# Two pairs of PSUM banks in turn for the own-part product between two graph layers

## The edit

In the second layer's preparation (L = 1) the own-part products of even chunks go to banks 4 and 5 and those of odd chunks to banks 6 and 7. A product therefore waits for the eviction of the chunk two before it (`own_ok` of c - 1) and not for that of the chunk before. VectorE evicts from the pair in turn. The second layer's first dense product, which writes bank 4, gets a wait for the first nine evictions. The first layer's preparation (L = 0) stays as it was.

```diff
+        def own_bank(L, c):
+            return 4 if L and c % 2 == 0 else 6
+
...
             def own_product(L, c):
                 S = PS_[L]
                 pe.wait_ge(S["t_ok"], c + 1)
-                if c:
-                    pe.wait_ge(S["own_ok"], c)
+                if c > L:
+                    pe.wait_ge(S["own_ok"], c - L)
                 of = chunk(c) if L else tslot[:, c % 2, :]
                 for h in range(2):
-                    last = t.matmul(ps[:, 6 + h, 0:HALF], wr[L][:, :], of[:, h * HALF:(h + 1) * HALF],
+                    last = t.matmul(ps[:, own_bank(L, c) + h, 0:HALF], wr[L][:, :], of[:, h * HALF:(h + 1) * HALF],
                                     start=True, stop=True)
                 last.then_inc(S["own"], 1)
...
                 k0, k1 = (k * HI * HALVES // SU for k in (part, part + 1))
                 if k0 == 0:
                     pe.wait_ge(AS[1]["added"], q + 1)
+                    if q == 0:
+                        pe.wait_ge(PS_[1]["own_ok"], NC - 1)
...
                 dve.wait_ge(S["own"], c + 1)
-                v.tensor_scalar(chunk(c).rearrange("p (h n) -> p h n", h=2), ps[:, 6:8, 0:HALF], bc[1][:, 0:1], None,
-                                ALU.add).then_inc(S["own_ok"], 1)
+                at = own_bank(1, c)
+                v.tensor_scalar(chunk(c).rearrange("p (h n) -> p h n", h=2), ps[:, at:at + 2, 0:HALF], bc[1][:, 0:1],
+                                None, ALU.add).then_inc(S["own_ok"], 1)
```

## What the kernel has to compute

```python
def _sage_conv(x, src, dst, W_l, W_r, b):
    msg = x[src]
    agg = jax.ops.segment_sum(msg, dst, num_segments=N_NODES)
    cnt = jax.ops.segment_sum(jnp.ones_like(dst, dtype=x.dtype), dst, num_segments=N_NODES)
    agg = agg / jnp.maximum(cnt, 1.0)[:, None]
    return agg @ W_l + x @ W_r + b          # "own part": x @ W_r + b

h = jnp.maximum(_layernorm(x, axis=-1), 0.0)
h1 = jax.nn.relu(_sage_conv(h, src, dst, W_l0, W_r0, b0))
h2 = jax.nn.relu(_sage_conv(h1, src, dst, W_l1, W_r1, b1))
x = x + h2
# then the interaction layer: relu over edges of pairs of rows, summed by node, and an update
```

## Baseline

| what | value |
|---|---|
| time, median of 3 runs | 1647.03 us (1644.14 to 1647.19) |
| the profiled execution's own time | 1644.32 us |
| its span | 1642.5 us |
| TensorE busy | 1429.2 us (87%) |
| VectorE busy | 1394.0 us (85%) |
| ScalarE busy | 1009.9 us (61%) |
| GpSimd busy | 999.7 us (61%) |
| mean granted TensorE clock | 0.952 of full speed |
| HBM traffic | 149 GB/s over the span |

### Profiler output for the unedited kernel

One profiled execution on the slowest core, in us unless ns is written; L12 is line 12 of the kernel. 1 busy time (PEld: TensorE's weight loads), 2 busy tenths in 40 slices (PEclk: granted clock), 3 DMA queues, 4 the chain that ended last, 5 costly groups with the idle time before them and its releaser, 6 DMA issues. The chain is left out here.

```text
span 1642.5 us, 43233 instructions
## 1 busy us (share of the span) xinstructions
PE 1429.2 (87%) x16208; PEld 1228.5 (75%) x16208; DVE 1394.0 (85%) x4293; ACT 1009.9 (61%) x1990; POOL 999.7 (61%) x1033
## 2 busy tenths in 40 slices
PE   1614888999999989999996499999999999999997
PEld 1302666777777667777776499999999999999997
DVE  7968797999999347777767599999999999999997
ACT  1724676787778520000005388888888878788885
POOL 4363606787850027777702677777777777777773
PEclk9855899999999999999997799999999999999999
DMA  3004725564653169999961244444454444444442
GB/s 114 1 1 120 277 105 195 196 240 173 223 209 134 29 203 300 301 309 306 292 204 35 71 114 115 122 113 123 114 123 121 115 116 112 113 121 115 122 115 61
DMA packets 125002, 245.15 MB, mean 149 GB/s; under 512 B 21784, under 2 KB 76201, under 8 KB 124794
## 3 DMA queue, kind: packets, MB, share of 16 engines
q1 hardware_dynamic: 95179, 184.46, 33.6%
q0 software_dynamic: 28032, 57.34, 14.0%
q10 hardware_dynamic: 1584, 0.59, 0.1%
HBM read 172.37 MB, written 73.14 MB: 149 GB/s over the span
## 5 line engine op out<-in xcount | busy, mean ns | idle before, releaser
L1427 PE MATMUL ps<-slab,room 125*128 125x128 bf16 x6762 | 435.6, 219 | 0.0
L987 ACT ACTIVATE slab<-ps 128x980 f16<-128x980 f32 x256 | 321.3, 1277 | 118.3 <-PE ps L1200 103.1
L1427 PEld LDWEIGHTS ps<-slab,room 125*128 125x128 bf16 x6762 | 393.1, 98 | 0.0
L899 POOL DMA_INDIRECT cells<-b_rows,work x319 | 305.8, 959 | 97.0 <-issue 91.4
L1099 ACT ACTIVATE lnw<-iota_w,keys 128x126 f32<-128x126 f32 x900 | 290.9, 389 | 1.6 <-POOL slab L890 1.6
L1418 PE MATMUL ps<-inv,hot 125*128 125x128 bf16 x2700 | 260.5, 221 | 3.7 <-DVE hot L2097 3.7
L1211 PE MATMUL ps<-slab,room 128*128 128x320 f16 x1568 | 252.2, 301 | 0.1
L1227 PE MATMUL ps<-slab,room 128*128 128x320 f16 x1568 | 225.0, 299 | 0.0
L1200 PE MATMUL ps<-hot 128*128 128x245 bf16 x1024 | 161.7, 283 | 49.3 <-DVE hot L1765 38.5
L859 POOL DMA_INDIRECT hot<-t_rows,pairs x160 | 165.7, 1036 | 51.7 <-issue 48.2
L1227 PEld LDWEIGHTS ps<-slab,room 128*128 128x128 f16 x1568 | 152.6, 98 | 58.3 <-issue 2.7
(11 more groups left out here) (346 smaller groups left out, 2284.4 us busy)
## 6 DMA issues: line engine op xcount, KB each, us to landing
slabs_d<-slab SPq DMA_DIRECT2D x14, 3920.0 KB, 13.2
slab<-slabs_d SPq DMA_DIRECT2D x98, 560.0 KB, 5.2
hot<-lane_d SPq DMA_DIRECT2D x50, 576.0 KB
keys<-up_d SPq DMA_DIRECT2D x50, 128.0 KB
inv<-inv_row SPq DMA_DIRECT2D x32, 160.0 KB
cells<-b_rows,work POOLq DMA_INDIRECT x319
keys<-down_d SPq DMA_DIRECT2D x50, 96.0 KB
t_rows<-room SPq DMA_DIRECT2D x1, 3200.0 KB, 13.7
```

The source lines that it names most:

```text
L899: p.indirect_dma_start(rows_g[gi % RS][:, j, :], None, b_rows, bass.IndirectOffsetOnAxis(ap=node_t[:, t:t + 1], axis=0)).then_inc(e_gath[g ...
L987: a.activation(slab[par][:, :, u * UB * BW:(u + 1) * UB * BW].rearrange("p h (k d) -> p k h d", k=UB), psum_unit(u).rearrange("p k (h d) - ...
L1427: last = t.matmul(to, end_hot[g // 3][0:BN, u:u + P], bt[0:BN, bt_at(tile, w), k, :], start=False, stop=w == w1 - 1 and k == TERMS - 1)
```

## Expected

Between the layers TensorE's chain, linked through VectorE's evictions, was taken as the bound. Eight chunks by 0.53 us gave 4.3 us, less 0.1 us for queueing: 1647.0 - 4.2 = 1642.8 us, range 1639.8 to 1646.2 us.

## Timing with the edit

Run time stayed within half a per cent, down by 0.42%.

| | before | after |
|---|---|---|
| median of six runs each | 1646.05 us | 1638.53 us |
| lowest and highest | 1644.14 to 1647.19 us | 1637.98 to 1639.94 us |
| span of the profiled execution | 1642.5 us | 1636.5 us |

The ratio is 0.9958 with a 95% interval of 0.9945 to 0.9970: 6.9 us less (4.9 to 9.1). The forecast was 1642.8 us, 4.2 us less, in a range of 1639.8 to 1646.2 us. Of the way from 1642.8 to 1638.53 us, 1.0 us is the starting point: the forecast counted from 1647.0 us, and over six runs the kernel before took 1646.05 us. The rest, 3.3 us by the medians, is the gain itself.

The account below looks back on a forecast made before the run.

Parts of the forecast that it names:

- The waiting for the eviction sets the pace between the layers: Ten chunks between the layers: each own-part product waits for VectorE's previous eviction, 0.52 us of a 2.39 us chunk.
- A chunk would fall by the 0.52 us of idle time, to 1.87 us: Between the layers, with a second pair of banks the product follows the transposes at once: 2.39 - 0.52 = 1.87 us.
- Eight links: Between the layers, nearly the whole wait goes in eight chunks, 0.53 us each, put at 4.3 us.
- 8 x 0.53: The gain between the layers: eight chunks by 0.53 us of removed wait, put at 4.3 us.
- VectorE is the next limit, at 1.71 us a chunk: Between the layers, VectorE's subtraction of 0.83 us and eviction of 0.88 us limit next, just below TensorE's 1.87 us.
- The 0.1 us taken off for its queueing: VectorE between the layers: its queueing was allowed 0.1 us, leaving a gain of 4.2 us.
- The extra wait before the second layer costs nothing: Before the second layer, waiting for nine evictions is free: the ninth is done while TensorE works on the tenth product.
- The gain passes through to the end: Behind the stretch TensorE is busy 60.00 of 60.00 us, so the 4.2 us should reach the kernel's end.
- The clock could cost 4 us: Denser chunks might keep the clock down for eight more products: +4 us, 1651 us; chance of slower overall 0.04.

## Looking back

### Why the forecast had the direction right and the size wrong

**The main cause of the gain.** The kernel became 6.9 us faster because TensorE no longer waits, chunk by chunk, for VectorE's eviction of the product just made. With the four banks kept and only the old wait put back, the kernel took 1645.07 us against 1646.14 us for the kernel before, ratio 0.9999 (0.9989 to 1.0008). With the new wait, on the same chip, it took 1639.17 us, ratio 0.9958 (0.9944 to 0.9971). Between the layers a chunk, from product start to product start, fell from 2.39 us to 1.63 us. The hand-overs between the ten chunks are nine links: the first is worth 1.08 us at full clock, the other eight 6.07 us together, and with 0.08 us at the end of the stretch that is 7.2 us.

**The waiting for the eviction sets the pace between the layers: right.** The forecast read this from the 0.52 us of idle time in front of each product. The changed kernel shows no idle time there, and with the old wait it is back at 0.52 us.

**A chunk would fall by the 0.52 us of idle time, to 1.87 us: the step that failed.** It fell by 0.76 us, to 1.63 us. The idle time is counted from the listed end of the transposes to the start of the product. But a matmul that waits for nothing starts before the listed end of the one ahead of it. In the changed kernel the product starts 0.55 us after the transposes start, though those are listed with 0.71 us. So a wait costs the 0.52 us shown and also the 0.16 us of overlap that it prevents. The rest, 0.07 us, is a slower product: behind a wait its four matmuls are listed with 1.31 us and the transposes follow 1.15 us after its start, without a wait 1.24 and 1.08 us. 0.52 + 0.16 + 0.07 = 0.75 us, within rounding the 0.76 us measured. What makes the product slower is not shown; behind a wait the loading of its first weights starts only 0.03 us ahead of it, without a wait 0.10 us. The Trainium skill, page "TensorE: Matmul & The Clock Gate", section "Single matmul latency", gives a lone bf16 matmul of N columns (398 + N) / 2.4 ns at full clock and, in the section "Back-to-back issue gap", N / 2.4 + 2.5 ns from one to the next; the difference is an estimate of 163 ns by that page. The trace agrees, with 0.71 - 0.55 = 0.16 us for float32 transposes, though the ends that it lists are themselves modelled.

**Eight links: one too few.** The first link showed no idle time in the profile before, since the first product and the transposes behind it ran at the lower clock there and are listed up to 0.05 us before the next product; that product waited all the same, and started 0.15 us after the eviction's end. In a kernel that kept the old wait for the first five links and freed only the last four, the first product ran at full clock, and the first link, still held by the wait, took 2.70 us from start to start with 0.91 us of idle time; in the changed kernel it took 1.62 us. It was worth 1.08 us (0.91 us and the 0.16 us of overlap), more than any other, because VectorE did the first chunk's low term ahead of its eviction, and that low term waited for ScalarE. In time that kernel was 3.1 us (1.6 to 4.8) under the kernel before, about 4 x 0.76 and not the 5.4 us that a smaller price for each link and some one-off gain would have made. The term was 8 x 0.53, put down as 4.3 us (it is 4.2); measured, with the clock's share taken out, it is 1.08 + 6.07 = 7.15 us.

**VectorE is the next limit, at 1.71 us a chunk: too high, and not shown to be the limit.** Its two operations were added as listed, 0.83 and 0.88 us. In the changed kernel they start 0.74 and 0.88 us apart and their turn comes every 1.62 us. TensorE needs 1.08 + 0.55 = 1.63 us and waits for nothing, so TensorE sets the pace. VectorE's evictions stay 1.68 us behind the starts of their products from the first chunks to the last (579.28 against 577.60 us, 592.28 against 590.60 us), so it keeps up. It lists no gap, but that does not prove it full: each low term starts 0.73 us after ScalarE's high term (580.16 against 579.43 us), and in the kernel before, where VectorE had been idle for 0.40 us, that distance was 0.74 us. How much slack it has was not measured. The 0.1 us taken off for its queueing was not lost.

**The extra wait before the second layer costs nothing: right, but without room to spare.** The first dense product starts 1.08 us after the last own-part product, the same distance as between product and transposes in every chunk. The ninth eviction, for which it waits, ended at 590.65 + 0.88 = 591.53 us, and the dense product started at 591.68 us. These 0.15 us are what lies between an eviction's end and the product that it releases elsewhere in these traces.

**The gain passes through to the end: right.** The second layer took 267.69 us before and 267.42 us after, and what follows 778.00 and 777.40 us. A single profile cannot show this closely: a second profile of the changed kernel took 1047.8 us from the end of the stretch to the end of the kernel, the first 1044.8 us, the kernel before 1045.7 us. The timed ratios can. The 7.2 us of the stretch came out as 6.9 us in two comparisons (4.9 to 9.1 and 4.8 to 9.2 us).

**The clock could cost 4 us: it did not.** A denser order did not hold the clock down; the stretch ran at full clock. The product of the first chunk ran mostly or wholly at 1.2 GHz in the profile before (granted clock 0.50) and in both with the old wait and four banks (0.55 and 0.50). It ran at 2.4 GHz with only the last four links freed and with the shortened eviction, whose code up to that point has the old order too. So the order of the chunks does not set it; what does is open. That all three slow ones have the full old wait, and none of the other four, may be coincidence in seven profiles. It lengthened the stretch of the profile before by 0.9 us, and these are not counted in the 7.2 us.

**A shorter link without new banks.** With one pair of banks and an eviction of 2 x 40 instead of 2 x 320 columns (the other columns are left out of the result), chunks took 1.81 and 2.01 us in turn and the kernel was 4.9 us (3.1 to 6.9) under the kernel before. The 1.81 us are the wait's own loop: 1.37 us from product to eviction, 0.29 us of eviction, 0.15 us to the next product. For the full eviction the same sum is 1.36 + 0.88 + 0.15 = 2.39 us, exactly what the kernel before shows. The 2.01 us come from VectorE's order, in which the eviction stands behind a low term that waits for ScalarE.

**How much of the miss is the gain.** The forecast took 4.2 us off 1647.0 us, and the kernel before took 1646.05 us over six runs. This 1.0 us of the miss comes from the three runs it started from. The bottom of the range lay 7.2 us under that start, so the measured gain of 6.9 us alone would have stayed just inside it.

**What stays open.** In one comparison the kernel with the old wait and four banks was 1.7 us under the kernel before by the medians, with an interval of 0.9982 to 1.0000. The second comparison, 0.9999, speaks for scatter, but its interval leaves room for 1.8 us less to 1.3 us more, so a small effect of the banks or the layout is not ruled out by time. Between the layers there is none in the steady chunks: with four banks and the old wait they took 2.38 or 2.39 us again.

### What to carry to other kernels

Price a hand-over between engines from start to start, not by the idle time in front of the waiting instruction. Add up the loop (start of the product to start of the eviction, eviction, release) and compare it with the time that the waiting engine's own operations take from start to start where nothing waits; on TensorE the idle column was a third too small. Then look which engine comes next, and do not add its listed durations either: VectorE's add up to 1.71 us, yet it kept up with TensorE's 1.63 us. Since TensorE waited for nothing any more, the second pair of banks gave all that it could.

### What the hardware showed that was not expected

- A TensorE wait on another engine costs more than its idle time: 0.52 us shown, 0.76 us real in the steady chunks. 0.16 us of that is overlap of matmuls that the wait prevents, 0.07 us a slower product behind it (1.15 instead of 1.08 us to the next operation).
- Two VectorE operations in a row on different tiles start closer together than the first one's listed time: 578.54 to 579.28 us is 0.74 us for one listed with 0.82 us.
- The granted clock in a stretch differs between executions with the same code ahead of it: the first product ran mostly at the lower clock in three of seven profiles, and the stretch took 25.31, 25.24 and 25.08 us there. An estimate for full clock is 24.4 us (the 21.34 us of the kernel with only the last four links freed, with these links and the end put back at the old pace), so the low clock made it 0.7 to 0.9 us longer. One profile pair alone would have credited this to the change.
- The start of the stretch lay between 570.74 and 576.20 us in these profiles, though what runs before it is the same. A change of 7 us is judged by the timed ratios and by the length of its own stretch, not by the difference of two spans.
